# Six states of sixteen by token, selects by pairs, and new half-tiles for the work beside the scans

### What is the reference?

```python
xz = x @ in_proj_w.T + in_proj_b;  x_main, z = split(xz)
xc = silu(causal_conv4(x_main) + conv_b)                 # 256 channels
ssm = xc @ x_proj_w.T + x_proj_b                         # B (16), C (16), one delta per token
delta = softplus(ssm[..., -1:]);  A = -exp(A_log)
def step(h, t):                                          # h: 256 channels x 16 states
    h = exp(A * dt[t]) * h + dt[t] * B[t] * xc[t]        # dA * h + dBx
    y[t] = sum_n(h * C[t]) + D * xc[t]
r  = (y * silu(z)) @ out_proj_w.T + out_proj_b + x;  x1 = LN(x + LN(r) * gamma + beta)
h  = silu(fp4(x1) @ fp4(w_gate).T) * (fp4(x1) @ fp4(w_up).T)
out = LN(x1 + fp4(h) @ fp4(w_down).T)                    # fp4: blocks of 16 along the last axis
```

### Which lines change?

States 2, 5, 8, 11, 14 and 15 are now made by token (before: 3, 7, 11 and 15), in a ring of two buffers instead of one. The other ten states are selected in five pairs per half (before: four selects of three states). The slots of the other work come from one table per engine, with new values; TensorE's sums over the states keep theirs. `down` goes by one chunk of 128 tokens in place of two, `ssm_by_channel` by one block, and the log of the softplus is a piece of its own.

```diff
+    PAIRS = ((0, 1), (3, 4), (6, 7), (9, 10), (12, 13))
+    BY_TOKEN = (2, 5, 8, 11, 14, 15)
     SEL_RING = 2
-    SELECTED = GROUP - 1
...
-        sel_B = sb("sel_B", [P, SEL_RING, SELECTED * CH, P])
-        dbx_tok = sb("dbx_tok", [P, CH, DI])
+        sel_B = sb("sel_B", [P, SEL_RING, 2 * CH, P])
+        dbx_tok = sb("dbx_tok", [P, 2, CH, DI])
...
+        TE_AT = dict(x1qT=0, down=(2, 2, 2, 2), gate_up=(2, 3, 6, 8), bias=4, residual=9, turn=6, rows=(8, 9), ssm=12,
+                     out_proj=(9, 11), x_tok=(13, 15), xT=17, conv0=(18, 19, 20, 20), conv1=(21, 21, 21, 23),
+                     z=(27, 29), hqT=(28, 29), down_res=30, sums_from=11, sums_lag=5)
+        AC_AT = dict(x1qT=0, gate_up=(3, 5, 8, 9), y=(3, 5), out=8, rows=11, silu_z=13, silu_gate=9, ssm=13, ln=13,
+                     x_tok=(13, 14), xT=16, conv=21, step_h=21, x1=22, order_dt=25, silu_conv=25, z=(28, 30),
+                     step_x1=27, hqT=(29, 31), by_token=(0, 5, 9, 17, 20, 24), save=(13, 18, 27))
+        VE_AT = dict(stats_out=1, mom_out=1, skip=6, gate=7, stats_r=11, mom_r=12, amax_h=(12, 17), centre=13,
+                     sum_s=17, stats_s=19, inv_h=19, mom_s=19, scaled_h=(19, 19), add_h=(21, 21), round_h=(22, 25),
+                     amax_x1=23, scaled_x1=26, add_x1=27, round_x1=28)
+        GP_AT = dict(select=(0, 4, 5, 10, 12), out=2, xb=3, hidden=(4, 5), rstd_r=7, scale_h=8, softplus=9, rstd_s=9,
+                     scale_x1=12, back_h=(11, 13), back_x1=14)
...
-                    if g is not None and k in (1, 4, 9):
-                        select_B(g, (1, 4, 9).index(k) + 1)
+                    for q in range(1, len(PAIRS)):
+                        if g is not None and k == GP_AT["select"][q - 1]:
+                            select_B(g, q)
...
-            def dbx_by_token(g, q, c):
+            def dbx_by_token(g, i, c):
...
-                    if N * g + n >= GROUP:
-                        act.wait_ge(dbx_placed, 2 * (N * g + n - GROUP + 1))
-                last = A.activation(dbx_tok[:, c, :], x_tok[:, g % 2, c, :], ACT.Copy,
+                    if turn >= 2:
+                        act.wait_ge(dbx_placed, 2 * ((turn - 2) // len(BY_TOKEN) * N + BY_TOKEN[(turn - 2) % len(BY_TOKEN)] + 1))
+                last = A.activation(dbx_tok[:, turn % 2, c, :], x_tok[:, g % 2, c, :], ACT.Copy,
...
-                    if g is not None and u % (2 * GROUP) in (1, 2, 3, 4):
-                        dbx_by_token(g, u // (2 * GROUP), u % (2 * GROUP) - 1)
-                    if e2 is not None and u == 1:
+                    for i in range(len(BY_TOKEN)):
+                        if g is not None and 0 <= u - AC_AT["by_token"][i] < CH:
+                            dbx_by_token(g, i, u - AC_AT["by_token"][i])
+                    if e2 is not None and u == AC_AT["x1qT"]:
                         drain_x1qT(e2)
...
-                    if f is not None and u == (11 if s == 1 else 9):
+                    if f is not None and u == (11 if s == 1 else AC_AT["rows"]):
                         drain_rows(f)
-                    if s > 1 and u == 10 and (f is not None or e2 is not None):
+                    if f is not None and u == (13 if s == 1 else AC_AT["ssm"]):
+                        drain_ssm(f)
+                    if s > 1 and u == AC_AT["silu_z"]:
                         if s == 2:
                             silu_z(1)
                         if f is not None:
                             silu_z(f)
-                        if e2 is not None:
-                            silu_gate(e2)
-                    if f is not None and u == (13 if s == 1 else 11):
-                        drain_ssm(f)
+                    if e2 is not None and u == AC_AT["silu_gate"]:
+                        silu_gate(e2)
+                    if f is not None and u == (13 if s == 1 else AC_AT["ln"]):
+                        log_ssm(f)
...
-                    if n % GROUP == SELECTED:
-                        last = T.transpose(dbx_ps[:, m, c * P:(c + 1) * P], dbx_tok[:, c, m * P:(m + 1) * P], ident[:, :])
-                    else:
+                if n in BY_TOKEN:
+                    i = len(BY_TOKEN) * g + BY_TOKEN.index(n)
+                    pe.wait_ge(dbx_tok_ready, i + 1)
+                    for c in range(CH):
+                        last = T.transpose(dbx_ps[:, m, c * P:(c + 1) * P], dbx_tok[:, i % 2, c, m * P:(m + 1) * P],
+                                           ident[:, :])
+                else:
+                    q = [n in pair for pair in PAIRS].index(True)
+                    i = len(PAIRS) * g + q
+                    at = PAIRS[q].index(n) * CH
+                    pe.wait_ge(sel_ready, i + 1)
+                    for c in range(CH):
                         last = T.matmul(dbx_ps[:, m, c * P:(c + 1) * P], x_tok[:, g % 2, c, m * P:(m + 1) * P],
-                                        sel_B[:, j // GROUP % SEL_RING, n % GROUP * CH + c, :], start=True, stop=True)
+                                        sel_B[:, i % SEL_RING, at + c, :], start=True, stop=True)
```

More of the change, by code:

```diff
@@ L71, in mamba_fp4_ffn_kernel @@
     GROUPS = N // GROUP
+    PAIRS = ((0, 1), (3, 4), (6, 7), (9, 10), (12, 13))
+    BY_TOKEN = (2, 5, 8, 11, 14, 15)
+    assert sorted(sum(PAIRS, BY_TOKEN)) == list(range(N))
     SEL_RING = 2
-    SELECTED = GROUP - 1
     C_RING = 3
@@ L814, in _ @@
                         drain_z(1, u - 13)
[L815 to L819, removed]
+                    if e2 is not None and u in AC_AT["gate_up"]:
+                        drain_gate_up(e2, AC_AT["gate_up"].index(u))
+                    for b in range(2):
+                        if e is not None and u == AC_AT["y"][b]:
+                            drain_y(e, b)
+                    if e3 is not None and u == AC_AT["out"]:
                         normalise_out(e3)
-                    if f is not None and u == (11 if s == 1 else 9):
+                    if f is not None and u == (11 if s == 1 else AC_AT["rows"]):
                         drain_rows(f)
-                    if s > 1 and u == 10 and (f is not None or e2 is not None):
+                    if f is not None and u == (13 if s == 1 else AC_AT["ssm"]):
+                        drain_ssm(f)
+                    if s > 1 and u == AC_AT["silu_z"]:
                         if s == 2:
@@ L834, in _ @@
                         drain_x_tok(1, 1)
-                    if s > 1 and f is not None and u in (13, 15):
-                        drain_x_tok(f, (u - 13) // 2)
-                    if early is not None and u == 16:
+                    for i in range(2):
+                        if s > 1 and f is not None and u == AC_AT["x_tok"][i]:
+                            drain_x_tok(f, i)
+                    if early is not None and u == (max(16, AC_AT["xT"]) if s == 1 else AC_AT["xT"]):
                         drain_xT(early)
-                    if early is not None and u == 21:
+                    if early is not None and u == AC_AT["conv"]:
@@ L840, in _ @@
                         drain_conv(early)
-                    if e2 is not None and u == 21:
+                    if e2 is not None and u == AC_AT["step_h"]:
                         step_of_h(e2)
-                    if e is not None and u == 23:
+                    if e is not None and u == AC_AT["x1"]:
                         normalise_x1(e)
-                    if f is not None and u == 25:
+                    if f is not None and u == AC_AT["order_dt"]:
                         order_dt(f)
-                    if early is not None and u == 26:
+                    if early is not None and u == AC_AT["silu_conv"]:
@@ L848, in _ @@
                         silu_conv(early)
-                    if early is not None and u in (28, 30):
-                        drain_z(early, (u - 28) // 2)
-                    if e is not None and u == 28:
+                    for m in range(BLKS):
+                        if early is not None and u == AC_AT["z"][m]:
+                            drain_z(early, m)
+                    if e is not None and u == AC_AT["step_x1"]:
                         step_of_x1(e)
-                    if e2 is not None and u in (29, 31):
-                        drain_hqT(e2, u - 29)
-                        drain_hqT(e2, u - 28)
@@ L856, in _ @@
-                    if g is not None and g % 2 == 0 and u in (9, 17, 25):
-                        save_h(g, u // 8 - 1)
+                    for i in range(2):
+                        if e2 is not None and u == AC_AT["hqT"][i]:
+                            drain_hqT(e2, 2 * i)
+                            drain_hqT(e2, 2 * i + 1)
+                    if g is not None and g % 2 == 0 and u in AC_AT["save"]:
+                        save_h(g, AC_AT["save"].index(u))
                 if g is not None and g % 2 == 0:
@@ L1163, in _ @@
                         place_ffn_weights(u - 1)
-                    if e3 is not None and u == 3:
+                    if e3 is not None and u == VE_AT["stats_out"]:
```

(100 more changed lines are left out.)

106 lines of the change are left out of this document (59 added, 47 removed).

### What did one profiled run look like?

The page is one execution under the profiler, slowest core; times in us unless marked ns, Lnnn a source line. Parts: engine busy times, 40 slices in busy tenths (PEclk is TensorE's granted clock), DMA queues, the critical chain, the costliest instruction groups (busy, mean ns, idle before and its releaser), DMA issues.

```text
span 640.1 us, 10511 instructions
## 1 busy us (share of the span) xinstructions
PE 569.0 (89%) x3888; PEld 464.5 (73%) x3888; DVE 478.9 (75%) x719; ACT 437.9 (68%) x780; POOL 474.5 (74%) x362
## 2 busy tenths in 40 slices
PE   6899998999989999899989999999987898788164
PEld 3468786877687888779687887879786788676143
DVE  3499879677669967896759867896769858993823
ACT  2587776967696959686786959686795658444242
POOL 1266978787879977888778977888788977995433
PEclk9899999999999999899989999899989999999697
DMA  3501312231123112131113113131203112000000
GB/s 95 214 18 70 99 67 75 93 84 66 67 85 100 67 67 101 29 138 67 62 41 100 66 67 102 34 116 67 83 19 83 67 67 100 0 2 18 0 16 17
DMA packets 21857, 43.63 MB, mean 68 GB/s; under 512 B 2882, under 2 KB 16686, under 8 KB 17710
## 3 DMA queue, kind: packets, MB, share of 16 engines
q1 hardware_dynamic: 21806, 42.96, 20.2%
HBM read 40.58 MB, written 2.37 MB: 67 GB/s over the span
## 4 chain that ended last, share of the span: by engine, by line
PE 64%; ACT 12%; DVE 10%; POOL 6%; issue 6%; DMA 1%; SPq 0%; DVEq 0%; POOLq 0%; ACTq 0%
PE dbx_ps L1403 19%; PE y_ps L1422 12%; PE f_ps L1317 8%; PE gr_ps L1472 4%; DVE hs L1028 4%; PE dbx_ps L1401 4%; POOL hc L501 3%; PE f_ps L1502 3%; ACT L713 2%; ACT dA L713 2%; PE f_ps L1363 2%; ACT L687 1%; PE gr_ps L1440 1%; PE f_ps L1352 1%; ACT L666 1%
## 5 line engine op out<-in xcount | busy, mean ns | idle before, releaser
L501 POOL TENSOR_TENSOR hc<-hs,C_rep 128x1024 f32<-128x1024 f32 x128 | 303.9, 2375 | 91.2 <-DVE hs L1028 54.5
L1403 PEld LDWEIGHTS dbx_ps<-sel_B,x_tok 128*128 128x128 f32 x1536 | 190.9, 192 | 57.4 <-issue 28.8
L1403 PE MATMUL dbx_ps<-sel_B,x_tok 128*128 128x128 f32 x1536 | 208.3, 279 | 14.0 <-DVE hs L1028 13.4
L1028 DVE TENSOR_TENSOR_SCAN hs<-dA,h_last,dbx_ps 128x512 f32<-128x512 f32 x128 | 161.9, 1272 | 54.2 <-PE dbx_ps L1403 38.0
L1028 DVE TENSOR_TENSOR_SCAN hs<-dA,dbx_ps 128x512 f32<-128x512 f32 x128 | 154.3, 1213 | 53.4 <-PE dbx_ps L1403 37.1
L713 ACT ACTIVATE dA<-dt_rep,A_neg 128x512 f32<-128x512 f32 x256 | 177.1, 716 | 17.6 <-DVE hs L1028 13.6
L1422 PE MATMUL y_ps<-ident,hc 128*128 128x128 f32 x1024 | 149.3, 277 | 0.1
L1422 PEld LDWEIGHTS y_ps<-ident,hc 128*128 128x128 f32 x1024 | 121.9, 144 | 1.2 <-issue 0.7
L725 ACT ACTIVATE dbx_tok<-x_tok,Bdt_tok 128x256 f32<-128x256 f32 x128 | 63.4, 497 | 0.0
L1317 PE MATMUL f_ps<-xT,conv_wT 128*128 128x512 f32 x112 | 57.5, 600 | 0.0
L1401 PE MATMUL dbx_ps<-ident,dbx_tok 128*128 128x128 f32 x256 | 40.6, 283 | 15.3 <-ACT dbx_tok L725 12.4
(11 more groups left out here) (241 smaller groups left out, 773.8 us busy)
## 6 DMA issues: line engine op xcount, KB each, us to landing
C_rep<-C_dram SPq DMA_DIRECT2D x32, 1024.0 KB, 4.8
x_front<-in_L_attn_x_dram SPq DMA_DIRECT2D x8, 256.0 KB, 2.8
x_epi<-in_L_attn_x_dram SPq DMA_DIRECT2D x8, 256.0 KB, 2.8
dt_raw<-dt_dram SPq DMA_DIRECT2D x7, 256.0 KB, 5.6
out_dram<-out_sb SPq DMA_DIRECT2D x7, 256.0 KB, 2.3
hs<-in_L_attn_in_proj_w_dram SPq DMA_DIRECT2D x1, 256.0 KB, 2.7
C_dram<-ssm_rows SPq DMA_DIRECT2D x8, 32.0 KB, 3.9
out_dram<-out_sb SPq DMA_DIRECT2D x2, 128.0 KB, 1.8
```

What stands on the lines that cost most here:

```text
L501: G.tensor_tensor(hc[:, j % HC_RING, :, :], hs[:, j % H_RING, :].rearrange("p (m t) -> p m t", m=BLKS), C_rep[:, at:at + 1, :].broadcast_t ...
L1028: V.tensor_tensor_scan(h, dA[:, j % DA_RING, m, :], dbx_ps[:, m, :], first, ALU.mult, ALU.add)\
L1403: last = T.matmul(dbx_ps[:, m, c * P:(c + 1) * P], x_tok[:, g % 2, c, m * P:(m + 1) * P], sel_B[:, j // GROUP % SEL_RING, n % GROUP * CH + ...
```

### How fast was the old version?

| | |
|---|---|
| time, median of three | 642.32 us |
| the profiled execution's own time | 641.83 us |
| its span in the profile | 640.1 us |
| mean granted TensorE clock | 0.969 |
| busy share: TensorE / its weight loads | 89% / 73% |
| busy share: VectorE, GpSimd, ScalarE | 75%, 74%, 68% |
| chain that ended last: PE, ACT, DVE, POOL, issue | 64%, 12%, 10%, 6%, 6% |

### Did it help?

The kernel now needs 5.1% less time.

The changed kernel takes 609.22 us (median of 4 runs, 608.89 to 611.0) against 642.29 us beside it: a ratio of 0.9493, with a 95% interval of 0.9468 to 0.9518. The profiled execution took 609.08 us, its span is 607.4 us.

What follows compares the result with a forecast made beforehand. TensorE's matmuls, led by placing dBx, were taken to set the pace around the scans, with ScalarE the rest of the chain: 642.3 - 11.5 (placements) - 6 (ScalarE's late stretch) + 2.5 (added ScalarE work) = 627.3 us, range 614 to 641 us.

Steps and rivals of the forecast that it cites:

- right in sign: Whole kernel: faster by over 0.2% with a chance of 0.78, within 0.2% 0.06, slower 0.16.
- TensorE's pace, and the price of a placement: Placing dBx on TensorE around the scans: 32 half-tile placements go from selects to transposes, 0.45 us less each, 14.4 us.
- Only four fifths of it counts: TensorE's share of the chain between scans: four fifths of the 14.4 us saved reach the time, 11.5 us.
- 2.5 us are charged for the added copies: ScalarE: 64 more copies (32 us, mostly in idle time) and one more table change per half cost TensorE 2.5 us.
- The fear behind the charge: ScalarE's added copies and table changes do not all fit its idle third; some reaches TensorE, 2.5 us.
- ScalarE's late stretch gives back 1 us in each of six halves: ScalarE at about 317 to 329.8 us, TensorE waiting for its copies: new half-tiles give 6 us in all.
- The mechanism in it: ScalarE runs silu, log and table loads before a state's last copies; moving silu of z and log behind them gives 6 us.
- The way to a slower end: ScalarE falls behind, first state and SSM rows come late: TensorE stands some 24 us, ending near 649 us; slower 0.16.

### Why was the prediction wrong in size and right in sign?

The forecast was 627 us with 614 to 641 us; measured were 609 us. The main cause is that the kernel was relieved on two sides at once, and the second was counted at a third of its size. Between the first and the last scan TensorE's busy time fell by 15.9 us and its idle time by 16.2 us, 32.1 of the 33 us. The dearest miss: the new half-tiles, forecast to give 6 us, gave 18 us when they were run with the old states. Halves are counted from 0 to 7 here, and the front stretch is half-tiles 8 to 17 or so of each half.

*TensorE's pace, and the price of a placement* (0.89 us by selects, 0.44 us by transposes, 32 placements, 14.4 us): right. With the new half-tiles in place, going over to six states by token took the ratio to before from 0.9719 to 0.9493, which is 0.0226 x 642 = 14.5 us, give or take 3 us by the two intervals; the stretch between the scans lost 13.2 us. That 14.4 and 14.5 agree so closely is luck.

*Only four fifths of it counts, 11.5 us, since the rest of the chain is ScalarE's, and 2.5 us are charged for the added copies*: too low, 9 us where 14.5 us came. With the new half-tiles ScalarE's front stretch has left the chain; another of its stretches is in it, 16 us in a middle half, but TensorE waits only 0.5 us at its end, where it waited 2.2 us before. So nearly all of the cheaper placing counted. The 64 added copies cost next to nothing there: idle was 17.5 us without the new states and 17.8 us with them, and one wait for a copy is listed, 0.9 us in half 0. The extra changes of table (52 loads, 48 before) come with the half-tiles and lie within the 18 us that these gained. The fear behind the charge was real for the other case: on the old half-tiles the new states raised TensorE's idle from 34.0 to 40.3 us, and the kernel took 633.3 us, a ratio of 0.9862, with four of the five waits of a middle half for ScalarE.

*ScalarE's late stretch gives back 1 us in each of six halves, 6 us*: this is the step that failed. With the old states, the new half-tiles alone took 625.4 us, a ratio of 0.9719, 18 us (15.6 to 20.5 by the interval). The term was three times too small. Three things were missing from the 6 us.
- The stall was 2.2 us in each of halves 2 to 6, and it went entirely. The chain shows ScalarE's whole stretch of 12.6 us, and 1 us a half was a guess at a part of it; TensorE's idle time at its end stands in the trace, and is the better measure.
- Behind the stall the granted clock stood at 0.50 for 3.4 us in each of halves 3 to 6. In a middle half without it about as many matmuls (485 for 484) took 1.4 us less, so the four falls cost some 5.6 us. They stand in the page of before, in its row of the clock, and the forecast had no term for them. After the change two falls stand in the last halves, so about half of this came back.
- The last two halves had 7.3 and 10.7 us of TensorE's idle time, mostly in waits for scans (2.2 us of the 7.3 are the stall), and came down to 5.1 and 5.5 us. The forecast had no term for these waits.

*The mechanism in it (the last copies of a state by token come late because silu and log stand ahead of them)*: too narrow. With silu of z and the log alone moved behind the copies, the kernel before took 644.9 us, a ratio of 1.0028: a wait of 2.2 us reappeared about 1 us later, for the drain of x_tok (x by token, which TensorE turns and ScalarE copies out), and the clock fell as before. When TensorE's requests moved too (SSM by token from half-tile 10 to 12, x_tok from 12 and 14 to 13 and 15, with ScalarE's pieces in the matching order, and a few neighbours), the kernel before came down to 630.8 us, 0.9799, and TensorE had no idle time left in a middle half. The same pieces put back in the changed kernel cost 13 us (622.4 us). What remains open is a part of the change that no run takes alone: within a half-tile TensorE's sums now come ahead of its other pieces. It doesn't end the waits, since the changed kernel with the old half-tiles has it and waits.

*The way to a slower end (ScalarE falls behind and TensorE stands 3 us or more per half)*: it didn't happen with the new half-tiles. With VectorE's and GpSimd's places put back, though, the changed kernel took 628.2 us: ScalarE waited 1.6 us for a layer norm's scale, and passed on 1.2 us to TensorE. So the places have to fit together. The front stretch and the places of VectorE and GpSimd cost 13 and 19 us when taken out alone (11 and 17 us by the ratios), and all the new half-tiles together bring some 24 us to the new states (0.9862 less 0.9493). The sum is above that, by the ratios not clear of noise; such shares should not be added. Which of VectorE's and GpSimd's places matter wasn't tried, nor was what they give with old places elsewhere.

### What carries over to other kernels?

Where engines run in fixed order and one sets the pace, read its idle time at the point where it waits, and add what its clock loses behind the wait; the length of the other engine's stretch in the chain says little (12.6 us with a wait of 2.2 us before, another of 16 us with a wait of 0.5 us after). A late engine's backlog is not cured by moving one piece: the wait goes over to the next result that is asked of it, so move the requests as well. Added work on a side engine is free or not depending on the slots of everything else, and what two changes do alone (here 18 and 9 us) need not add up to what they do together (33 us here).

### What did the runs show of the hardware?

In the kernel before, the granted clock fell to 0.50 for 3.4 us right behind waits of TensorE of only 2.2 us, in halves 3 to 6 (counted from 0). TensorE had been busy for 1.21 of the 3.40 us up to the end of the wait in half 4, and for 94% of the time between the scans. The length of the wait doesn't settle it. In half 2 of the same kernel a wait of 2.2 us had no such fall behind it, and none was seen behind the waits of 1.4 us for ScalarE, neither with the new states on the old half-tiles nor in the changed kernel with the front stretch put back. But with the front stretch alone moved in the kernel before, the clock fell at 101.8 us, 2.2 us behind a wait of 0.9 us, and at 518.3 us, at a wait of 1.2 us. After the change it still fell in the last two halves, at waits of 2.7 and 2.2 us for scans. What decides whether the clock falls isn't shown.

The falls also differ between executions of one kernel: the new states on the old half-tiles took 632.2 us at a mean granted clock of 0.979 and 636.3 us at 0.968. So the falls in one profile need not be those of the median.
